# Adding expert rows to their tokens' rows during the attention, in place of gathering them at the end

**Trace summary.** How to read it: one execution, slowest core, us unless ns; L and a number is a source line. 1 busy time by engine, 2 the same in 40 slices (tenths; PEclk the granted TensorE clock), 3 DMA queues, 4 the chain that set the end, 5 groups by cost and what they waited for, 6 DMA issues and landing times. The chain is left out here.

```text
span 1573.9 us, 23133 instructions
## 1 busy us (share of the span) xinstructions
PE 1097.0 (70%) x6992; PEld 809.7 (51%) x6992; DVE 1186.1 (75%) x2175; ACT 494.6 (31%) x991; POOL 671.1 (43%) x558
## 2 busy tenths in 40 slices
PE   4516556464406987888578988898978898566655
PEld 3415555343303776877136656666656565344444
DVE  6588997864694698877688787777776777477776
ACT  2426666110045442322013332333232333122221
POOL 0032110337800237776652707070706070877774
PEclk9857888566757998999789999999999999788897
DMA  9442222999734004444225564555554555366664
GB/s 342 136 157 109 108 89 103 271 321 308 261 108 135 1 4 141 171 168 150 94 92 166 161 187 141 162 170 173 150 164 140 164 175 169 91 198 196 196 199 132
DMA packets 254749, 251.98 MB, mean 160 GB/s; under 512 B 19520, under 2 KB 239040, under 8 KB 252608
## 3 DMA queue, kind: packets, MB, share of 16 engines
q1 hardware_dynamic: 207008, 182.87, 37.1%
q10 hardware_dynamic: 35360, 34.35, 7.2%
q0 software_dynamic: 12288, 33.57, 6.9%
HBM read 145.60 MB, written 105.12 MB: 159 GB/s over the span
## 5 line engine op out<-in xcount | busy, mean ns | idle before, releaser
L1729 POOL TENSOR_TENSOR j_acc<-j_acc,j_pr 128x1024 f32<-128x1024 f32 x80 | 189.3, 2367 | 19.0 <-DVEq L1801 8.0
L1595 PE MATMUL j_hp<-j_xT,j_wa 128*128 128x256 f32 x768 | 183.7, 382 | 0.0
L1595 PEld LDWEIGHTS j_hp<-j_xT,j_wa 128*128 128x128 f32 x768 | 147.5, 192 | 27.9 <-issue 8.1
L1729 POOL TENSOR_TENSOR j_acc<-j_pr 128x1024 f32<-128x1024 f32 x8 | 18.8, 2350 | 327.1 <-DVEq L1801 327.1
L1902 POOL DMA_INDIRECT m_gt<-slots_out,m_ix x128 | 127.1, 993 | 56.3 <-issue 31.0
L1117 POOL DMA_INDIRECT slots_in<-g_xr,SIDX x108 | 122.2, 1132 | 38.3 <-issue 30.8
L1620 PE MATMUL j_slot<-K,j_sh 128*128 128x512 f32 x224 | 116.1, 637 | 21.8 <-DVE j_prod L1762 12.4
L1770 DVE TENSOR_REDUCE j_sc<-j_prod 128x32 f32<-128x1024 f32 x104 | 127.7, 1228 | 3.6
L1620 PE MATMUL j_slot<-V,j_sh 128*128 128x512 f32 x224 | 113.3, 621 | 21.1 <-DVE j_pr L1793 15.7
L1669 ACT COPY j_ob<-j_op 128x512 f32<-128x512 f32 x96 | 56.3, 587 | 212.7 <-PE j_op L1607 212.6
L595 PE MATMUL c_vtp<-ident,c_v 128*128 128x128 f32 x256 | 47.5, 363 | 105.6 <-DVE c_v L519 105.6
(11 more groups left out here) (309 smaller groups left out, 2529.0 us busy)
## 6 DMA issues: line engine op xcount, KB each, us to landing
slots_in<-zero SPq DMA_DIRECT2D x24, 1024.0 KB, 11.0
j_xs<-slots_in SPq DMA_DIRECT2D x96, 256.0 KB, 3.1
j_wa<-in_L_ffn_W_dram SPq DMA_DIRECT2D x192, 128.0 KB
slots_out<-j_ob ACTq DMA_DIRECT2D x96, 256.0 KB, 2.6
v_powers<-c_v SPq DMA_DIRECT2D x16, 1024.0 KB, 3.9
e_table<-padded_taps SPq DMA_DIRECT2D x32, 512.0 KB, 7.2
e_table<-v_powers SPq DMA_DIRECT2D x32, 512.0 KB, 6.6
j_wb<-in_L_ffn_W_dram SPq DMA_DIRECT2D x96, 128.0 KB, 3.0
```

Of the source, the lines that this page charges most:

```text
L1595: last = pe.matmul(hp[b][:, i, :], WA[b][:, i, d, :], xT[b][:, d, :], start=(d == 0), stop=(d == KD - 1))
L1729: pool.tensor_tensor(dst, first[:], PR[n % NPR][:], ALU.add).then_inc(folded, 1)
```

**Timings so far.**

| what | before |
|---|---|
| median of 3 runs | 1575.43 us (1574.43 to 1579.29) |
| profiled execution, its own time | 1575.7 us |
| span of its trace | 1573.9 us |
| busy PE, DVE, ACT, POOL | 70%, 75%, 31%, 43% |
| mean DMA rate | 160 GB/s |
| granted TensorE clock, mean | 0.868 of full speed |

**Reference program.**

```
xn = layernorm(x)
q, k, v = split(xn @ Wqkv)                       # 8 heads of 32, 4096 tokens
# tele: softmax over 13 offsets (0, 1, 2, 4, ..., 2048) back from each token
# low: (elu(q)+1) @ kv / normaliser;  conv: 7-tap causal convolution of v
s = xn + (tele + conv + low) @ Wo
weights, indices = top_k(softmax(xn @ Wg), 4)    # of 32 experts
y = 0
for e in range(32):
    tok, w = tokens that chose e, and their weights
    y = y.at[tok].add((silu(xn[tok] @ W1[e]) * (xn[tok] @ W3[e]) @ W2[e]) * w)
z = (silu(xn @ Ws1) * (xn @ Ws3)) @ Ws2          # the shared expert
out = x + s * silu(y + z)
```

**Modification.** A slot row is two words longer and carries the token's number and its weight; unfilled slots carry the number of one of 256 spare rows past the last token and a weight of zero. The scatter therefore starts from four copies of each token row, with those words filled in, in two buffers where there were four. In the middle stage ScalarE multiplies the output rows by the carried weight as it copies them, and GpSimd, between its folds, adds them by indirect transfers to their tokens' rows in DRAM, on top of the shared expert's; one group's adds are waited for before the next group's start. Token rows are loaded four groups ahead (two before), into eight buffers. The end stage has no gathers and no expert sums; the skip row is added by TensorE with an identity product, ScalarE forms the lower part of the feature map, and its loops are unrolled.

```diff
@@ projections and routing: sync, then gpsimd
-                for j in range(RING):
-                    sp.dma_start(xr[j][:], token_rows(xn1_dram, j)).then_inc(row_in[j], 16)
+                def load_rows(j):
+                    b = j % COPIES
+                    sp.dma_start(xr[b][:, :, 0:D], token_rows(xn1_dram, j).unsqueeze(1).to_broadcast([P, TOPK, D])
+                                 ).then_inc(row_in[b], 16)
...
+                    link(pool.tensor_copy(xr[b][:, :, D:ROW], INFO[:, j, :, :]))
                     for n in range(TOPK):
                         pool.indirect_dma_start(xs_dram, bass.IndirectOffsetOnAxis(SIDX[:, j, n:n + 1], 0),
-                                                xr[j % RING][:], None, bounds_check=SLOTS - 1, oob_is_err=False
-                                                ).then_inc(sent[j % RING], 16)
+                                                xr[b][:, n, :], None, bounds_check=SLOTS - 1, oob_is_err=False
+                                                ).then_inc(sent[b], 16)
@@ experts and attention: scalar
                 def move_out(g):
                     act.wait_ge(o_ready, g + 1)
-                    if g >= 2:
-
-                        act.wait_ge(stored[g % 2], 16 * (g // 2))
-                    act.copy(ob[g % 2][:], op[:]).then_inc(ob_ready, 1)
-
-                def store(g):
-                    act.wait_ge(ob_ready, g + 1)
-                    act.dma_start(o_dram[g * GT:(g + 1) * GT, :].rearrange("(t p) d -> p t d", p=P), ob[g % 2][:]
-                                  ).then_inc(stored[g % 2], 16)
+                    if g >= NOB:
+
+                        act.wait_ge(added, 32 * (g - NOB + 1))
+                    for t in range(2):
+                        ins = act.activation(ob[g % NOB][:, t, :], op[:, t, :], ACT.Copy,
+                                             scale=xs[g % NXS][:, t, D + 1:ROW])
+                    ins.then_inc(ob_ready, 1)
@@ experts and attention: gpsimd
-                for h in range(NH):
-                    for i in range(1, NO):
...
+                def add_to_tokens(g):
+                    pool.wait_ge(ob_ready, g + 1)
+                    if g:
+
+                        pool.wait_ge(added, 32 * g)
+                    for t in range(2):
+                        pool.indirect_dma_start(y_dram, bass.IndirectOffsetOnAxis(
+                            xs[g % NXS][:, t, D:D + 1].bitcast(U32), 0), ob[g % NOB][:, t, :], None,
+                            bounds_check=T + GT - 1, oob_is_err=False, compute_op=ALU.add).then_inc(added, 16)
+
+                for t in range(STEPS * NH + TAIL):
+                    h, s = t // STEPS, t % STEPS
+                    if h < NH and s > NO:
+                        fold(h, s - NO)
+                    for g in due(gate_step, t - 2):
+                        add_to_tokens(g)
+                pool.wait_ge(added, 32 * NGR)
@@ end stage: gpsimd, tensor and scalar
-                    for n in range(TOPK):
-                        pool.indirect_dma_start(gt[b][:, n, :], None, o_dram,
-                                                bass.IndirectOffsetOnAxis(ix[b][:, n:n + 1], 0)).then_inc(got[b], 16)
...
+                    rows_of(pe, j)
+                    pe.matmul(ap[b][:], ident[:], xr[r][:], start=False, stop=False)
...
+                    act.activation(by_head(ex[b]), heads(Q, j), ACT.Relu, scale=-1.0).then_inc(min_ready, 1)
                     act.wait_ge(min_ready, j + 1)
-                    act.activation(ex[b][:], ex[b][:], ACT.Exp).then_inc(ex_ready, 1)
...
+                    act.activation(ex[b][:], ex[b][:], ACT.Exp, scale=-1.0).then_inc(ex_ready, 1)
```

More of the change, by code:

```diff
@@ L41 @@
 KCONV = 7
+ROW = D + 2
 LEAD = KCONV - 1
@@ L113, in clear_slots @@
     for i in range(first, last):
-        sp.dma_start(xs_dram[i * ROWS:(i + 1) * ROWS, :].rearrange("(p r) d -> p r d", p=P),
-                     zero[:].unsqueeze(1).to_broadcast([P, ROWS // P, D])).then_inc(cleared, 16)
+        rows = xs_dram[i * ROWS:(i + 1) * ROWS, :].rearrange("(r s p) d -> s p r d", p=P, s=2)
+        for s in range(2):
+            sp.dma_start(rows[s], zero[:, s, :].unsqueeze(1).to_broadcast([P, ROWS // GT, ROW])).then_inc(cleared, 16)
 def stage_norm_gate0(nc, x, weight, disha, ident, XN, G0, zero, xs_dram):
@@ L1456, in stage_experts_and_attention @@
     NPR = 6
+    NXS, NOB, AHEAD = 8, 4, 4
     TAIL = 6
@@ L1512, in stage_experts_and_attention @@
         gate_ready, o_ready, ob_ready = (k.sem(f"j_{n}") for n in ("gated", "o", "ob"))
-        stored = [k.sem(f"j_stored{b}") for b in range(2)]
+        added = k.sem("j_added")
         pl, vl, masked, movable = (k.sem(f"j_{n}") for n in ("pl", "vl", "masked", "movable"))
@@ L1529, in _, with load_tokens, load_weights @@
             def _(sp):
[L1530 to L1540, removed]
+                def load_tokens(g):
+                    if g >= NXS:
+                        sp.wait_ge(added, 32 * (g - NXS + 1))
+                    sp.dma_start(xs[g % NXS][:], xs_dram[g * GT:(g + 1) * GT, :].rearrange("(t p) d -> p t d", p=P)
+                                 ).then_inc(x_in[g % NXS], 16)
+                def load_weights(g):
+                    b, r = g % 2, g % RING
+                    e = sp.value_load(EXP[0:1, g:g + 1], min_val=0, max_val=NE - 1)
+                    if g >= 2:
                         sp.wait_ge(h_ready, g - 1)
@@ L1551, in _ @@
                 for n, j in enumerate(range(SENT_EARLY, NJ)):
-                    if n >= RING:
-                        sp.wait_ge(sent[n % RING], 16 * TOPK * (n // RING))
-                    sp.dma_start(xr[n % RING], token_rows(xn1_dram, j)).then_inc(row_in[n % RING], 16)
+                    if n >= 2:
+                        sp.wait_ge(sent[n % 2], 16 * TOPK * (n // 2))
+                    sp.dma_start(xr[n % 2][:, :, 0:D], token_rows(xn1_dram, j).unsqueeze(1).to_broadcast([P, TOPK, D])
+                                 ).then_inc(row_in[n % 2], 16)
                 sp.wait_ge(scattered, 1)
[L1559 to L1571, removed]
+                for g in range(AHEAD):
+                    load_tokens(g)
+                for g in range(NGR):
+                    load_weights(g)
+                    if g + AHEAD < NGR:
+                        load_tokens(g + AHEAD)
             @block.tensor
@@ L1716, in _, with fold @@
-                for b in ring:
-                    pool.wait_ge(sent[b], 16 * TOPK * len(range(SENT_EARLY + b, NJ, RING)))
+                                                xr[n % 2][:, i, :], None, bounds_check=SLOTS - 1, oob_is_err=False
+                                                ).then_inc(sent[n % 2], 16)
+                for b in range(2):
+                    pool.wait_ge(sent[b], 16 * TOPK * len(range(SENT_EARLY + b, NJ, 2)))
                 pool.sem_inc(scattered, 1)
-                for h in range(NH):
-                    for i in range(1, NO):
[L1722 to L1729, removed]
+                def fold(h, i):
+                    n = NO * h + i
+                    pool.wait_ge(weighed, n + 1)
+                    if h or i > 1:
+                        pool.wait_ge(folded, (NO - 1) * h + i - 1)
+                    first = PR[(n - 1) % NPR] if i == 1 else acc
+                    dst = K[:, h, :, :] if i == NO - 1 else acc[:]
+                    pool.tensor_tensor(dst, first[:], PR[n % NPR][:], ALU.add).then_inc(folded, 1)
@@ L1826, in stage_mix1 @@
         hT = [k.sb(f"m_hT{b}", [P, KD, P]) for b in two]
-        s1 = [k.sb(f"m_s1{b}", [P, D]) for b in two]
         th = [k.sb(f"m_th{b}", [P, D]) for b in two]
@@ L1943, in _, with convolved_and_rows @@
-                steps(pe, step)
+                        last = pe.transpose(qp[b][:, d, :], fq[b][:, d * P:(d + 1) * P], ident[:])
+                    last.then_inc(qp_ready, 1)
+                def convolved_and_rows(j):
+                    r, b = j % RING, j % 2
+                    pe.wait_ge(cT_in[r], 16 * (j // RING) + 16)
+                    if j >= 2:
+                        pe.wait_ge(res_ready, j - 1)
+                    for d in range(KD):
+                        pe.matmul(ap[b][:], cT[r][:, d, :], wo[:, d, :], start=(d == 0), stop=False)
+                    rows_of(pe, j)
+                    pe.matmul(ap[b][:], ident[:], xr[r][:], start=False, stop=False)
@@ new lines, in linear, with attended @@
+                def linear(j):
+                    b = j % 2
+                    pe.wait_ge(fqT_ready, j + 1)
+                    for m in range(KD):
+                        last = pe.matmul(lp[b][:, m, :], fqT[b][:, m, :], KVB[:, m, :], start=True, stop=True)
+                    last.then_inc(lp_ready, 1)
+                def attended(j):
+                    b = j % 2
+                    pe.wait_ge(hs_ready, j + 1)
+                    for d in range(KD):
+                        last = pe.transpose(hp[b][:, d, :], hs[b][:, d * P:(d + 1) * P], ident[:])
```

(81 more changed lines are left out.)

244 lines of the change are left out of this document (77 added, 167 removed).

**Effect.** The edit cost 12.1% of the run time.

| | before | after |
|---|---|---|
| median | 1574.93 us (4 runs) | 1768.75 us (4 runs, 1761.39 to 1769.69) |
| ratio to before | | 1.121, 95% interval 1.1185 to 1.1241 |
| profiled execution, its own time | 1575.7 us | 1769.7 us |
| span of its trace | 1573.9 us | 1767.9 us |
| busy PE, DVE, ACT, POOL | 70, 75, 31, 43% | 65, 64, 30, 48% |

The kernel became 194 us slower. Both traces are cut at the same two events: the end of the last scatter into the slots, and the issue of the first load of the end stage that brings rows to be mixed (the shared expert's rows before, the added rows after).

What follows compares the result with a forecast made beforehand. The end stage was taken as bound by GpSimd's gathers, with TensorE next. Sum: 1575.4 - 52 (end stage) + 8 (attention) + 2 (last add) + 2 (scatters), about 1535 us; range 1503 to 1580 with 8 chances in 10.

Steps and rivals of the forecast that it cites:

- that the adds fit beside the folds on GpSimd: Attention: 192 adding transfers, about 250 us beside 230.9 us busy on GpSimd, fit in 579.7 us; cost 8 us in all.
- VectorE's lead of six products: Attention, second half of each head: VectorE runs six products ahead of the folds, so waits only about 1 us a head.
- The strongest way to the other side: Attention: adding transfers serialised group after group, 8 us each, 96 groups 770 us for 580; a third exposed, kernel 1598 us.
- The chance of 0.14 for slower: Whole kernel: chance 0.14 of slower, beside 0.80 for faster by over 0.3% and 0.06 for within 0.3%.
- The end stage: End stage: removing 128 GpSimd gathers takes it from 212.6 to 160 us, 4.8 us a block plus 8; 52 us gained.
- a better clock: End stage: fewer stalls bring TensorE a better clock than 0.82, taking back some of its 151 us; no size given.
- The product that adds the skip row: End stage, TensorE: the added identity product, half of a two-part product of 43.3 us, costs about 21 us.
- The stages ahead: Scatters ahead of the attention: two buffers for four, each filled by a four times larger load, may lag; 2 us.

**Why the prediction was wrong.**

The forecast was 1535 us, a gain of 40; measured were 1768.75 us, a loss of 194. Its direction was wrong, and one step did it. In what follows the middle stage is the attention together with the experts; in the second half of each of its eight heads GpSimd folds VectorE's products into sums, and a fold half is the time from a head's first fold to its last, a gap the time from there to the next head's first.

**The step that failed: that the adds fit beside the folds on GpSimd, for 8 us.** The prediction set 192 adds of 1.13 us and 0.3 us between them at about 250 us (its own figures give 275), beside 230 us of folds in a stage of 580 us, and concluded that they fit. Two terms were too small or missing. An adding transfer takes GpSimd 1.59 us, not the 1.13 of the plain scatter (1.02 us for the same transfer with the adding taken out). And the wait for the previous group's landing stands in the same program as the folds and was counted as nothing in the sum: 177.5 us. With 543.7 us busy and 47 us between instructions, GpSimd was occupied for 768 us of a middle stage that went from 579.1 to 802.4 us. This is the main cause of the outcome: with the adds and the waits for them left out, the output rows stored plainly by ScalarE and all else of the change kept, the stage took 568.7 us and the kernel 1530.5 us. The cause has two parts, each tried alone. Writing in place of adding, with every wait kept, gave 111 us of the stage back. Adds into four separate arrays (three of them never summed), so that no group waits for the last, gave 80 us. That is less than the 177.5 us of waiting, because 156.8 us of it lay outside the fold halves, where GpSimd had been idle before. That GpSimd's program is full, and that the late token and weight loads only pass this on, is shown by deeper token and output buffers: alone they changed nothing (1769.8 us), while with four arrays they brought the kernel to 1595.5 us, from 1685.3 without them.

The wait itself can't be dropped on one array: consecutive groups may hold the same token, since each token goes to four experts. The Trainium skill, "DMA: Bandwidth & Descriptors", section "Rules for kernel authors", says that an accumulating transfer reads its destination and writes it later, that another write landing in between is lost, even one from the same ring, and that one has to wait for the earlier transfer's semaphore. The changed kernel does so; no run here overlapped adds to one array, so the loss itself is not shown. The same page, section "SWDGE vs HWDGE vs iDMA", ties adding during a transfer to GpSimd; the adds stand there in every run here, and other engines were not tried. By these two rules the adds could only go to the engine that holds the folds, with a wait behind each group.

**That VectorE's lead of six products would hide the burst.** It was taken at 1 us a head. The prediction put a third of the adds among the folds; 76 of 192 stood there. The fold halves grew from 250 to 418 us in all, and even without landing waits they took 394 us. Six products of lead, and token and output buffers that let GpSimd be four groups late, did not cover a half in which GpSimd has 50 us of work for 30. VectorE waited 74 us for folds, where it had waited 0.4 us, and 248 us once deeper buffers no longer made it wait for other things first.

**The strongest way to the other side** was named rightly: groups one after another, each from output to landing, folds and copies held back, 1598 us. It was sized too small: its turns of 8 us made an excess of 190 us over the stage, and only a third of that was taken as exposed. The turns measured 6.7 us, shorter than that, and yet the stage grew by 223 us: in the first half of a head the turns follow each other with nothing between, and in the second the folds come on top, which the count of turns left out. The chance of 0.14 for slower rested on a sum of busy times that left out waits inside an in-order program.

**The end stage** was forecast at a gain of 52 us by removing 128 gathers of about 1 us that bounded it. The direction and the mechanism held; the gain was 74.1 us. The estimate of 4.8 us a block was too long: the whole stage takes 130.7 us for 32 blocks, about 4.1 us each, with TensorE's clock at 0.96 where it was 0.83 and its longest products at 405 ns where they took 482. The prediction expected a better clock but put no number on it: it took 151 us of TensorE at the old clock, and 109.7 us were measured. The product that adds the skip row was forecast at 21 us and took 19.5.

**The stages ahead** were forecast to cost 2 us and cost 45: the scatters start 8.7 us later (594.8 for 586.1 us), which stays open, and from there to the last scatter's end it takes 36 us more. Of these, 27 us lie within the 108 scatters of the projections stage. GpSimd waits 12.1 us in them for row loads (1.8 us before), which is the reason foreseen, and 21.2 us for the small copies that fill in number and weight, which the prediction did not count. The stage then goes on from 777 to about 793 us, 4 us longer than before, while SyncE holds the stores of other results behind its waits for the scatters and ScalarE waits 61.2 us for its buffers. With the shared expert's stores issued by ScalarE the kernel gained 11 us.

**What to carry to other kernels.**

A wait inside an in-order program is occupancy: before moving work onto an engine that is idle "on average", sum its instructions, its gaps and the waits it will execute, for each half of the loop. Here 544 us of work were 768 us of program. Adds that need the earlier ones landed have a turn of issue plus landing, 6.7 us a group here. Other work placed between issue and wait would hide part of it; in the fold halves, where folds stood there, GpSimd waited 20.7 us for landings, and in the gaps 156.8 us. And a late consumer stops producers through whatever shares a queue with the load of its buffers; deepening these helps only after the consumer itself has room.

**What the runs showed of the hardware that was not expected.**

Adding during an indirect transfer costs GpSimd more time, not only the DMA engines: 1587 ns for an instruction over 128 rows of 1 KB, against 1018 ns when the same transfer writes. From the kernel that writes to the one that adds, the software queue's packets rose from 15,360 to 33,792 for the same bytes, and its share of the 16 engines' time from 6.7% to 14.6%. The time from issue to landing moved only from 3.2 to 4.0 us in the median.

TensorE's granted clock in the middle stage, a mean over its two levels of full and half speed, was lower where TensorE stood still more: 0.97 of full speed before, with TensorE busy 86% of the stage; 0.88 in the changed kernel, busy 69%; 0.85 with deeper buffers and the same stage time, busy 66%; and 0.94 with four arrays and deeper buffers, busy 81%. No run separates what the lower clock cost. It is not what bounds the changed stage: TensorE was idle for 31% of it, and with deeper buffers the clock fell further while the stage took the same time.
